# The output stage of one image and the convolution of the next as one stage, with the gate's product on VectorE

**Profiler page.** One profiled execution on the slowest core, in us unless ns is written; L12 is line 12 of the kernel. 1 busy time (PEld: TensorE's weight loads), 2 busy tenths in 40 slices (PEclk: granted clock), 3 DMA queues, 4 the chain that ended last, 5 costly groups with the idle time before them and its releaser, 6 DMA issues. The chain is left out here.

```text
span 38805.8 us, 602997 instructions
## 1 busy us (share of the span) xinstructions
PE 27030.3 (70%) x136872; PEld 18080.6 (47%) x136872; DVE 34078.0 (88%) x32704; ACT 26073.4 (67%) x62722; POOL 29853.2 (77%) x17748
## 2 busy tenths in 40 slices
PE   4477776677767777677766777677776777766666
PEld 3345553455535455355543555445553445534443
DVE  2289996999969999699996999879996999969999
ACT  0068885688838888388874888658885688845554
POOL 6659994799929999299983999659994799936665
PEclk7688888898878988789888898888988898888777
DMA  3346664566645666356554566546664566634444
GB/s 108 90 153 193 196 198 130 181 195 196 198 120 190 196 197 199 118 191 196 197 185 130 192 196 197 165 148 193 197 198 133 179 195 197 198 116 154 160 161 155
DMA packets 3067279, 6684.20 MB, mean 172 GB/s; under 512 B 645626, under 2 KB 1424348, under 8 KB 3058532
## 3 DMA queue, kind: packets, MB, share of 16 engines
q1 hardware_dynamic: 2624228, 5467.96, 42.8%
q0 software_dynamic: 442368, 1208.55, 10.9%
HBM read 6049.07 MB, written 625.80 MB: 172 GB/s over the span
## 5 line engine op out<-in xcount | busy, mean ns | idle before, releaser
L1391 POOL TENSOR_TENSOR f_hc<-f_hs,f_hc 128x1024 f32<-128x1024 f32 x8192 | 19688.8, 2403 | 1886.4 <-DVE f_hs L1317 1771.5
L1317 DVE TENSOR_TENSOR_SCAN f_hs<-f_da,f_hs,f_pb 128x512 f32<-128x512 f32 x15872 | 19750.4, 1268 | 0.0
L1219 ACT ACTIVATE f_da<-f_dt,aneg 128x512 f32<-128x512 f32 x16384 | 10923.5, 714 | 5069.6 <-DVE f_hs L1317 5034.0
L1078 PE MATMUL f_pb<-f_parts,sel 96*128 96x512 bf16 x16384 | 6724.9, 426 | 8108.3 <-DVE f_hs L1317 7969.4
L1334 DVE TENSOR_TENSOR f_pb<-f_pb,f_dtu 128x1024 f32<-128x1024 f32 x8192 | 9912.0, 1210 | 432.4 <-PE f_pb L1078 431.7
L1379 POOL DMA_INDIRECT f_g<-table,f_now x8064 | 8463.9, 1050 | 2280.4 <-issue 1177.5
L1089 PE MATMUL f_py<-ident,f_hc 128*128 128x128 f32 x65536 | 9914.2, 302 | 237.3 <-DVE f_ybuf L1324 206.0
L1089 PEld LDWEIGHTS f_py<-ident,f_hc 128*128 128x128 f32 x65536 | 8840.7, 157 | 1314.9 <-issue 647.3
L1238 ACT ACTIVATE f_g<-f_g,f_wrow 128x64 f32<-128x64 f32 x32256 | 8383.4, 334 | 0.0
L1078 PEld LDWEIGHTS f_pb<-f_parts,sel 96*128 96x128 bf16 x16384 | 1617.8, 101 | 12123.2 <-DVE f_hs L1317 11715.6
L1115 PE MATMUL f_pcv<-f_smp,f_wc 128*64 128x128 f32 x16128 | 3062.7, 341 | 30.9 <-ACT f_smp L1246 30.4
(11 more groups left out here) (152 smaller groups left out, 20676.4 us busy)
## 6 DMA issues: line engine op xcount, KB each, us to landing
f_hc<-crows SPq DMA_DIRECT2D x8192, 512.0 KB, 4.0
ysum<-f_ybuf SPq DMA_DIRECT2D x1024, 256.0 KB, 4.0
f_ybuf<-ysum SPq DMA_DIRECT2D x768, 256.0 KB, 4.2
f_g<-table,f_now POOLq DMA_INDIRECT x8064
table<-a_rows SPq DMA_DIRECT2D x32, 2112.0 KB, 15.5
gatebuf<-e_gate SPq DMA_DIRECT2D x256, 256.0 KB, 2.1
g_sm<-ysum SPq DMA_DIRECT2D x256, 256.0 KB, 2.8
g_gate<-gatebuf SPq DMA_DIRECT2D x256, 256.0 KB, 4.2
```

The lines of the kernel that those rows point to most:

```text
L1078: last = pe.matmul(pb[:, 2 * (p % 2) + j, :], sel[:, n:n + 1].to_broadcast([96, P]), parts[:, x.slot, :], start=True, stop=True)
L1219: act.activation(da[:, n % 4, :], dt[:, x.slot, :], ACT.Exp, scale=keep["aneg"][:, x.k * DST + n:x.k * DST + n + 1])\
L1317: dve.tensor_tensor_scan(turn(hs[:, n, :], x), turn(da[:, at, :], x), turn(pb[:, at, :], x), 0.0 if begins else hs[:, n, last_col:last_col ...
L1391: pool.tensor_tensor(hc[:, p, :], hs[:, 2 * p:2 * p + 2, :].rearrange("p a b -> p (a b)"), hc[:, p, :], ALU.mult).then_inc(s["hc_ready"], 1)
```

**Timings so far.**

| what | value |
|---|---|
| median of 3 runs | 38809.18 us |
| the profiled execution's own time | 38807.59 us |
| its span in the profile | 38805.8 us |
| mean granted TensorE clock | 0.849 |
| DVE busy | 34078.0 us (88%) |
| GpSimd (POOL) busy | 29853.2 us (77%) |
| TensorE (PE) busy | 27030.3 us (70%) |
| ScalarE (ACT) busy | 26073.4 us (67%) |

**Task.**

```python
x = x + _L0_conv_ref(_gn(x), L0_conv_w_grid, L0_conv_b_grid, L0_conv_w_conv)
x = x + _L1_conv_ref(_gn(x), ...)

def _L1_conv_ref(x, ...):
    y = lax.conv_general_dilated(x, conv_w, (1, 1), [(1, 1), (1, 1)], ...) + conv_b[None, :, None, None]
    yg = y.reshape(Bb, 2, C // 2, Hh, Ww)
    m = yg.mean((2, 3, 4), keepdims=True)
    v = ((yg - m) ** 2).mean((2, 3, 4), keepdims=True)
    y = silu(((yg - m) * lax.rsqrt(v + 1e-05)).reshape(...) * gn_g + gn_b)
    xb = y.transpose(0, 2, 3, 1)
    xm, z = jnp.split(_ln(xb, ln1_g, ln1_b) @ in_proj_w, 2, axis=-1)
    ...                              # depthwise convolution of xm, four scans, their sum: yv
    yv = _ln(yv, out_norm_g, out_norm_b) * silu(z)
    return (xb + yv @ out_proj_w).transpose(0, 3, 1, 2) + y
```

**Change tried.** A new stage, `stage_output_beside_conv`, takes the place of the output stage of images 0 to 6 and of the convolution stage of images 1 to 7. The first image's convolution and the last image's output keep their old stages. In the new stage TensorE does, in each turn from the second on, the transposes of 4 chunks, one convolution group, the 4 projections and one more convolution group; two groups are left for the end. The gate's product is on VectorE (`times_gate`), the image is normalized in one instruction of 128 partitions and two small ones, all constants are loaded once behind the image, and transposes and projections have two PSUM banks each. `xm` is allocated outside the loop over images. Cut to its core:

```diff
+def stage_output_beside_conv(nc, io, keep, img, nxt, y, base):
...
+    Q = 4
+    TURNS = LCH // Q
+    FIRST = 1
...
+        pt = ctx.enter_context(nc.psum_tensor(fresh("h_pt"), [P, 2, N], F32))
+        pout = ctx.enter_context(nc.psum_tensor(fresh("h_pout"), [P, 2, N], F32))
+        pcv = ctx.enter_context(nc.psum_tensor(fresh("h_pcv"), [P, 3, N], F32))
...
+            def groups(i):
+                n = 2 * (i - FIRST)
+                return ((n,), (n + 1,)) if i >= FIRST else ((), ())
...
+            LEFT = range(2 * (TURNS - FIRST), HCH)
...
+            @block.sync
+            def _(sp):
+                def load_cols(i):
+                    for q in SLOTS:
+                        wait(sp, "turned", Q * (i - 1) + q + 1)
+                        sp.dma_start(split(sm, q), io["ysum"][:, (Q * i + q) * ROWS:(Q * i + q + 1) * ROWS, :])\
+                            .then_inc(s[f"cols_loaded{q}"], 16)
...
+                def load_gate(i):
+                    for q in SLOTS:
+                        wait(sp, "proj_ready", Q * (i - 1) + q + 1)
+                        wait(sp, "gated", Q * (i - 1) + q + 1)
+                        sp.dma_start(gate[:, q, :], io["gatebuf"][:, chunk(i, q)]).then_inc(s[f"gate_loaded{q}"], 16)
...
+                def load_old(i):
+                    for q in SLOTS:
+                        wait(sp, "out_ready", Q * (i - 1) + q + 1)
+                        sp.dma_start(old[:, q, :], io["basebuf"][:, chunk(i, q)]).then_inc(s[f"old_loaded{q}"], 16)
...
+                def store(i):
+                    for q in SLOTS:
+                        wait(sp, "out_ready", Q * i + q + 1)
+                        sp.dma_start(io["out"][img][:, chunk(i, q)], res[:, q, :]).then_inc(s[f"stored{q}"], 16)
+                load_cols(0)
+                x1 = io["x1"][nxt].rearrange("c (y x) -> c y x", x=W)
+                sp.dma_start(xp[0:C, 1:HR + 2, 1:W + 1], x1[:, 0:HR + 1, :]).then_inc(s["x_loaded"], 16)
+                sp.dma_start(xp[C:P, 0:HR + 1, 1:W + 1], x1[:, HR - 1:H, :]).then_inc(s["x_loaded"], 16)
+                for dst, src in ((avg, io["gn_avg"]), (wo, io["wo"]), (cst, io["onorm"]), (avg2, io["grp_avg"]),
+                                 (wb, io["wb"]), (ccst, io["cst"])):
+                    sp.dma_start(dst[:, :], src).then_inc(s["cst_loaded"], 16)
+                load_gate(0)
+                load_old(0)
+                for i in range(TURNS):
+                    if i + 1 < TURNS:
+                        load_cols(i + 1)
+                        load_gate(i + 1)
+                    if i + 1 < TURNS:
+                        load_old(i + 1)
+                    store(i)
+                    if i == TURNS - 3:
+                        for half in range(2):
+                            sp.dma_start(base[half * C:(half + 1) * C, :],
+                                         io["x1"][nxt][:, half * HALF:(half + 1) * HALF])\
+                                .then_inc(s["base_loaded"], 16)
+                for q in SLOTS:
+                    sp.wait_ge(s[f"stored{q}"], 16 * TURNS)
+                sp.wait_ge(s["base_loaded"], 32)
...
+            @block.tensor
+            def _(pe):
+                def convolve(j):
+                    wait(pe, "y_ready", j - 2)
+                    for tap in range(TAPS):
+                        ky, kx = tap // 3, tap % 3
+                        last = pe.matmul(pcv[:, j % 3, :], wb[:, tap * P:(tap + 1) * P],
+                                         xp[:, ROWS * j + ky:ROWS * (j + 1) + ky, kx:kx + W],
+                                         start=(tap == 0), stop=(tap == TAPS - 1))
+                    last.then_inc(s["conv_ready"], 1)
+                pe.wait_ge(s["cst_loaded"], 16 * 6)
+                for i in range(TURNS):
+                    between, behind = groups(i)
+                    if i == FIRST:
+                        pe.wait_ge(s["xnorm_ready"], 3)
+                        pe.wait_ge(s["edge_ready"], 4)
+                    for q in SLOTS:
+                        n = Q * i + q
+                        wait(pe, "norm_ready", n + 1)
+                        wait(pe, "h_ready", n - 1)
+                        for b in range(ROWS):
+                            last = pe.transpose(pt[:, q % 2, b * P:(b + 1) * P], sm[:, q, b * P:(b + 1) * P],
+                                                ident[:, :])
+                        last.then_inc(s["turned"], 1)
+                    if i == 0:
+                        group_stats(None, pe, None, "pe", t, s1, None, HCH, eps, avg)
+                    for j in between:
+                        convolve(j)
+                    for q in SLOTS:
+                        n = Q * i + q
+                        wait(pe, "gated", n + 1)
+                        wait(pe, "out_ready", n - 1)
+                        pe.matmul(pout[0:C, q % 2, :], wo[:, :], hn[:, q, :], start=True, stop=True)\
+                            .then_inc(s["proj_ready"], 1)
+                    for j in behind:
+                        convolve(j)
+                for j in LEFT:
+                    convolve(j)
+                group_stats(None, pe, None, "pe", t, s2, None, HCH, eps, avg2)
...
+            @block.scalar
+            def _(act):
+                act.preload_act_table_set(LNEXP)
+                def take(j):
+                    wait(act, "conv_ready", j + 1)
+                    act.activation(y[:, j * N:(j + 1) * N], pcv[:, j % 3, :], ACT.Identity, bias=ccst[:, 0:1])\
+                        .then_inc(s["y_ready"], 1)
+                def squares(i):
+                    for q in SLOTS:
+                        wait(act, "dev_ready", Q * i + q + 1)
+                        act.activation(sq[:, q, :], sm[:, q, :], ACT.Square).then_inc(s["sq_ready"], 1)
+                def roots(i):
+                    for q in SLOTS:
+                        wait(act, "var_ready", Q * i + q + 1)
+                        act.activation(rs[:, q, :], rs[:, q, :], ACT.Ln, bias=eps[:, :], scale=1.0 / P)\
+                            .then_inc(s["ln_ready"], 1)
+                    for q in SLOTS:
+                        wait(act, "ln_ready", Q * i + q + 1)
+                        act.activation(rs[:, q, :], rs[:, q, :], ACT.Exp, scale=-0.5).then_inc(s["rstd_ready"], 1)
+                act.wait_ge(s["cst_loaded"], 16 * 6)
+                squares(0)
+                roots(0)
+                for i in range(TURNS):
+                    between, behind = groups(i)
+                    for q in SLOTS:
+                        n = Q * i + q
+                        wait(act, "turned", n + 1)
+                        wait(act, "proj_ready", n - Q + 1)
+                        act.activation(hn[:, q, :], pt[:, q % 2, :], ACT.Identity, scale=cst[:, 0:1],
+                                       bias=cst[:, 1:2]).then_inc(s["h_ready"], 1)
+                    if i == 0:
+                        group_stats(None, None, act, "act", t, s1, None, HCH, eps, avg)
+                    if i + 1 < TURNS:
+                        squares(i + 1)
+                    for j in between:
+                        take(j)
+                    if i + 1 < TURNS:
+                        roots(i + 1)
+                    for j in behind:
+                        take(j)
+                for j in LEFT:
+                    take(j)
+                group_stats(None, None, act, "act", t, s2, None, HCH, eps, avg2)
+                act.wait_ge(s["aff_ready"], 3)
+                for q in range(2):
+                    part = y[:, q * HALF // 2:(q + 1) * HALF // 2]
+                    act.activation(part, part, ACT.Silu, bias=aff[:, 1:2], scale=aff[:, 0:1])\
+                        .then_inc(s["silu_ready"], 1)
...
+            def _(dve):
+                spread = lambda a, q: a[:, q, :, None].to_broadcast([P, ROWS, P])
+                def centre(i):
+                    for q in SLOTS:
+                        wait(dve, f"cols_loaded{q}", 16 * (i + 1))
+                        dve.tensor_reduce(mean[:, q, :], split(sm, q), AX.X, ALU.add).then_inc(s["mean_ready"], 1)
+                    for q in SLOTS:
+                        wait(dve, "mean_ready", Q * i + q + 1)
+                        dve.scalar_tensor_tensor(out=split(sm, q), in0=spread(mean, q), scalar=-1.0 / P,
+                                                 in1=split(sm, q), op0=ALU.mult, op1=ALU.add)\
+                            .then_inc(s["dev_ready"], 1)
+                def scale(i):
+                    for q in SLOTS:
+                        wait(dve, "sq_ready", Q * i + q + 1)
+                        dve.tensor_reduce(rs[:, q, :], split(sq, q), AX.X, ALU.add).then_inc(s["var_ready"], 1)
+                    for q in SLOTS:
+                        wait(dve, "rstd_ready", Q * i + q + 1)
+                        dve.tensor_tensor(split(sm, q), split(sm, q), spread(rs, q), ALU.mult)\
+                            .then_inc(s["norm_ready"], 1)
+                def times_gate(i):
```

(143 more changed lines are left out.)

**Outcome.** The kernel now needs 1.6% less time.

The kernel takes 38204.57 us (median of 4 runs, 38201.0 to 38214.56) against 38810.47 us for the kernel before beside it (38808.26 to 38819.6): a ratio of 0.9844, 95% interval 0.9829 to 0.9858. It is 606 us faster. The forecast was 38,075 us, 735 us faster; the measured time lies in the range.

The account below looks back on a forecast made before the run. TensorE was taken to bound the merged turns: 76 us to turn 1, seven turns 163, two leftover groups 15, so 254 us against 359. Saving 105 at seven boundaries, 735 us, gave about 38,075 us, range 37,950 to 38,270.

Parts of the forecast that it names:

- That TensorE sets the turn: Merged turns: TensorE needs 22.7 us, 23.3 with gaps; VectorE is busy 19.3 us, its chain about 20 us.
- That TensorE's clock recovers: Merged turns: TensorE leaves the output stage's 0.58 clock, with the projection matmuls costed at full clock, about 3.6 us.
- The strongest way to a slower kernel: Boundary: TensorE's clock stays at 0.58, giving 377 us, 18 more than before, about 38,930 us; slower had chance 0.03.
- That turn 0 stays slow: Merged stage's start: squares wait for constants behind the image load until 33 us; turn 1 starts at about 76 us.
- That every turn from the first to the seventh is alike: Merged stage after turn 0: seven equal turns take 163 us.
- That the tail is unchanged: After a boundary's last convolution matmul: the remaining work up to the next stage takes as long as before.
- the 359 us: Old kernel's first boundary: time from the start of the output stage to the last convolution matmul.
- first among the things TensorE waits for: Old output stage: TensorE, busy 76.8 of 166 us, waits for the gate's product on GpSimd, 1593 ns each, and VectorE.
- The forecast's 105: Each boundary: 105 us saved, 254 us against 359; times seven, 735 us.

**Why the prediction was right, and where it missed.**

The cause of the outcome, 606 us less (38,810 to 38,205 us), is that convolution matmuls fill the waits of TensorE in the output turns. It arises at the seven boundaries, where one image ends and the next begins: from the output stage's start to the next layer norm stage it took 371.7 us in the mean and now takes 285.5. Putting all 16 convolution groups behind the turns, with everything else of the merged stage kept, gave 38,765 us, only 68 us better than before (ratio 0.9983 against 0.9844). So about 540 of the 606 us are the matmuls in turns. Of the 75.6 us that separate these two merged kernels at the first boundary, 57 are idle time of TensorE that is gone and 18 are the same matmuls at a higher granted clock. In windows: TensorE was busy 77 of 166 us of the old output stage at a granted clock of 0.58, and is busy 110 of 113 us in turns 1 to 5 of the new one at 0.97.

- **That TensorE sets the turn: right.** The forecast was 22.7 us of matmuls and 23.3 us a turn; it is 22.3, with one gap of 0.67 us. The terms were less exact than their sum. The 16 transposes were put at 3.7 us, from a row at the low clock, and take 2.3; two convolution groups take 15.9 us and not 15.4, and the projections 3.8 and not 3.6. VectorE was put at 19.3 us a turn and is busy 16.6 us, as its centring takes 684 ns without GpSimd beside it and not 1285. With the convolution behind the turns a turn was about 19 to 20 us long, set by the chain through VectorE (busy 97 of 143 us), so two groups of 7.9 us cost about 3 us.
- **That TensorE's clock recovers: right.** The strongest way to a slower kernel was a clock that stayed at the old output stage's 0.58, mostly the lower level of 1.2 GHz. It was 0.97 over turns 1 to 5, where the matmuls stand close together, nearly always the 2.4 GHz level. Where they were kept apart, with the convolution behind the turns, it was 0.65 in turns 1 to 7.
- **That turn 0 stays slow: right.** The forecast was 76 us until turn 1; it was 73.5. The image's load of 4.2 MB is issued ahead of the constants, and ScalarE waits 30.6 us for these. The Trainium skill, "DMA: Bandwidth & Descriptors", section "Queues, rings and completion order", says that each DMA engine consumes the descriptors of a ring in order; the trace agrees, as the first constant, issued 9.1 us behind the image's second half, landed with it, both at about 6302 us, and the last constant 2.3 us later. The order of the two loads was not changed in any run, so what an earlier load of the constants would bring stays open.
- **That every turn from the first to the seventh is alike: this step failed.** The sum had seven equal turns. Turn 6 took 39.9 us and not 22.3, because the raw image's second load of 4.2 MB, for the residual, was issued ahead of the columns of turn 7. VectorE waited 16.9 us for the columns, and TensorE 15.3 us for VectorE's additions behind them. With that load issued after the last turn's stores, the ratio fell from 0.9844 to 0.9814 (about 117 us) and the boundary from 285.5 to 268.1 us. That is some 17 us a boundary or 120 us in all, about as much as lies between the 735 us forecast and the 606 us measured.
- **That the tail is unchanged: missed by a little.** From the last convolution matmul to the next stage it took 21.5 us in place of 14.3 at the first boundary, and 16.8 at the last. The work in it is as long as before, 13 us until the SiLU's end; what grew is the empty time behind it, from 1.3 us to 8.2 at the first boundary and 3.8 at the last. At the last boundary the loop over images is left rather than repeated, so some 4 us go with the loop's end, which in the old kernel lay between the output and the convolution, inside the 359 us; there the last boundary was likewise about 5 us shorter (367.3 us against 370.2 to 373.5 us at the others). What makes the other 2 to 3 us was not tested.

The first boundary in sums: 359 to 264.6 us is 94.5 less; the tail takes 7.2 back, which leaves 87.2. The forecast's 105 loses 17.6 to turn 6 and 7.2 to the tail, and gets back about 7 from shorter start and turns. That the last two cancel is luck, and it is why the distance to the forecast looks like turn 6 alone.

The gate's product has no part in the gain, though the forecast named it first among the things TensorE waits for in the old output stage. On GpSimd in the merged stage it takes 1272 ns and not 693, and the kernel took 38,210 us (ratio 0.9841, not to be told from 0.9844), because a convolution group stands between the transposes and the projections and covers it. Moved to VectorE in the old kernel alone, it gave a ratio of 1.0006 (0.9996 to 1.0015).

**What to carry to other kernels.**

Two stages pay for being merged where one leaves an engine waiting on a chain and the other is that engine's work alone; the test is to keep the merged stage and only put the second stage's work behind the first, which here gave back nine tenths of the gain. Cost the loads of a merged stage as well as its engines: a large transfer that was harmless at a stage's start can stand ahead of the small ones that feed a running chain (17 of 285 us a stage here). An operation whose time is covered by another engine's work need not be moved to a faster engine.

**What the runs showed of the hardware.**

- GpSimd's and VectorE's element-wise work slow each other when they run together. In the old output stage the gate's product took 1593 ns and the centring (two inputs in SBUF) 1285 ns. With the product on GpSimd in the merged stage, where the two don't overlap, they took 1272 and 683 ns. VectorE's reductions, which have one input, did run beside these products and took 684 ns, as ever. The Trainium skill, "GPSIMD Engine Reference", section "1. Specifications", says that the two engines share SBUF interfaces, with contention where a VectorE instruction has two SBUF inputs; these durations agree.
- Issuing a load can take long behind a large one. The second half of the image's load into the padded tile (2.1 MB) took 9.04 us to issue and the first constant's behind it 11.68 us, where the other constants took 0.43 to 0.49 us each. Size alone doesn't do it: the two halves of the raw image, just as large, took 1.27 us to issue in all, and the four column loads behind them 0.33 to 0.48 us each, though these landed only 20.4 to 21.0 us later. The first image goes into a padded tile row by row and the raw image into one unbroken stretch; whether that makes the difference was not tested.
- The same projection on TensorE took a mean of 909 ns in the old stage, at a granted clock of 0.58, and of 601 ns in turns 1 to 5 of the merged one, at 0.97, with the same instruction. Over the whole merged stage, with its slow turn 0, the mean is 689 ns.
